# Reordering the second pass of a retention layer with a routed feed-forward: norms, evacuations, buffers and the expert gather

### What is the reference?

```python
def reference(...):
    def _L0_attn_ref(hidden_states, W_qkv, W_g, W_proj, decay):
        ...
            q, k, v = jnp.split(hidden_states @ W_qkv, [QK_DIM, 2 * QK_DIM], axis=-1)
            q = _apply_rotary(q, sin, cos, scale)
            k = _apply_rotary(k, sin, cos, 1.0 / scale)
            ...
            retention = jnp.einsum('bhtd,bhsd->bhts', q, k) * dk ** (-0.5)
            retention = retention * decay_mask[None]
            out = jnp.einsum('bhts,bhsv->bhtv', retention, v)
            ...
            normed = ((g - mu) * jax.lax.rsqrt(var + GN_EPS)).reshape(b, t, V_DIM)
            gate = jax.nn.silu(hidden_states @ W_g)
            proj_out = gate * normed @ W_proj
        ...
    def _L0_ffn_ref(x, ln_g, ..., b_up):
        ...
        z = (x - mu) * jax.lax.rsqrt(var + EPS) * ln_g + ln_b
        z_sent = jnp.mean(z, axis=1)
        z_bn = (z_sent - bn_mean) * jax.lax.rsqrt(bn_var + EPS) * bn_g + bn_b
        probs = jax.nn.softmax(z_bn @ Wr + br, axis=-1)
        idx = jnp.argmax(probs, axis=-1)
        gate = jnp.take_along_axis(probs, idx[:, None], axis=1)[:, 0]
        h = jax.nn.relu(jnp.einsum('bsd,bdh->bsh', z, W_down[idx]) + b_down[idx][:, None, :])
        y = jnp.einsum('bsh,bhd->bsd', h, W_up[idx]) + b_up[idx][:, None, :]
        return y * gate[:, None, None]

    x = L0_attn_hidden_states                       # (8, 4096, 1024) f32
    x = x + _L0_attn_ref(_layernorm(x, axis=-1), ...)
    x = x + _L0_ffn_ref(_layernorm(x, axis=-1), ...)
    return x
```

### What was edited?

It changes the order of work behind the last projection.

- VectorE norms tiles 8 to 19 and 22, 25 and 28 (before: 8 to 14, 17, 21, 25, 29). Five of them stand in the last round of the first pass, tile 13 in front of the copy of the sums, 14 to 16 in front of the logits.
- `z2` has 14 buffers instead of 10, `zt2` 18 instead of 16.
- TensorE transposes tiles 0 and 1 before the column sums, 13 tiles instead of 11 before the bias product, with two fillers instead of three; the others are spread over the groups by `TY_WITH`, all behind the first tile of a group.
- The gather of 128 rows of 1537 floats becomes two: 128 rows of 513 (down and its bias), then 66 rows of 1024 (up and its bias). `wu_bf` is written in two halves, and the first norm of ScalarE in the loop comes a group later.
- The memset of the two rows of ones goes from VectorE to GpSimd.

```diff
 T_ORDER = t_order()
 T_SEQ = {what: n for n, what in enumerate(T_ORDER)}
-Z2_DVE = [8, 9, 10, 11, 12, 13, 14, 17, 21, 25, 29]
+Z2_DVE = list(range(8, 20)) + [22, 25, 28]
 Z2_ACT = [t for t in range(NT) if t not in Z2_DVE]
 HG = [(0,), (1,)] + [(t, t + 1) for t in range(2, NT, 2)]
 HG_OF = {t: g for g, tiles in enumerate(HG) for t in tiles}
+
+
+N_PRE = 13
+TY_WITH = {0: (14,), 1: (15,), 2: (16, 17), 3: (18,), 4: (19, 20), 5: (21,), 6: (22, 23), 7: (24,),
+           8: (25, 26), 9: (27,), 10: (28, 29), 11: (30,), 12: (31,)}
...
            + [wp_sb[:, 2 * (t - 24):2 * (t - 24) + 2, :].rearrange("p k n -> p (k n)").bitcast(F32)
               for t in range(24, 28)]
            + [x_sb[t % 4][:] for t in range(28, 32)])
-    z2 = [z_sb[:], qn[:], kn[:], rt1[:], rt2[:], qr[:], ao1[:, 0:1024], ao1[:, 1024:2048], kr[0][:], kr[1][:]]
-    NZ2 = 10
+    z2 = [z_sb[:], qn[:], kn[:], rt1[:], rt2[:], qr[:], ao1[:, 0:1024], ao1[:, 1024:2048], kr[0][:], kr[1][:],
+          kT[:], sT[:], U[:, 0:1024], U[:, 1024:2048]]
+    NZ2 = 14
     zt2 = [r[:, j // 2, (j % 2) * 1024:(j % 2 + 1) * 1024] for r in (v_sb, gate, aog) for j in range(4)]
-    zt2 += [zT[0][:], zT[1][:], U[:, 0:1024], U[:, 1024:2048]]
-    NZT = 16
+    zt2 += [zT[0][:], zT[1][:], tabq[:], tabk[:], tab1[:, 0:1024], tab1[:, 1024:2048]]
+    NZT = 18
     hT = [qT[0:66, j * 256:(j + 1) * 256] for j in range(4)]
     ggT_last = [tabq[:], tabk[:]]
-    we_f = wp_sb[:, 8:12, :].rearrange("p k n -> p (k n)").bitcast(F32)[:, 0:1537]
-    wd_f = we_f[:, 0:512]
-    wu_f = we_f[0:66, 512:1537]
+    we_f = wp_sb[:, 8:12, :].rearrange("p k n -> p (k n)").bitcast(F32)
+    wd_f = we_f[:, 0:513]
+    wu_f = we_f[0:66, 1024:2048]
     wd_bf = wp_sb[:, 12, 0:512]
     wu_bf = wp_sb[:, 13, :]
...
                     ln1(i + 1)
                 if i <= NT:
                     gn(i - 1)
+                if i == NT + 1:
+                    E.wait_ge(S["o_mm"], 4 * NT)
+                    E.wait_ge(S["a2"], NT - 1)
+                    E.memset(qT[64:66, :], 1.0).then_inc(S["hones"], 1)
+                    E.wait_ge(S["hones"], 1)
                 ln2(i - 2)
             E.wait_ge(S["idx"], 1)
-            E.indirect_dma_start(out=we_f, out_offset=None, in_=d_we,
+            E.indirect_dma_start(out=wd_f, out_offset=None, in_=d_wd,
                                  in_offset=bass.IndirectOffsetOnAxis(ap=idx[:, 0:1], axis=0)
-                                 ).then_inc(S["we_in"], 16)
+                                 ).then_inc(S["wd_in"], 16)
+            E.indirect_dma_start(out=wu_f, out_offset=None, in_=d_wu,
+                                 in_offset=bass.IndirectOffsetOnAxis(ap=idx[0:66, 0:1], axis=0)
+                                 ).then_inc(S["wu_in"], 16)
...
                 for _ in range(n):
                     E.matmul(PO[0][:], ident[:], wp_sb[:, 15, 0:512], start=True, stop=True)
+
+            ty(0)
+            ty(1)
             E.wait_ge(S["ao"], 4 * NT)
-
             E.wait_ge(S["zacc"], NT - 1)
             E.wait_ge(S["ones"], 1)
             E.wait_ge(S["nsum"], 1)
             for k in range(KF):
                 E.matmul(PS[:, k:k + 1], zacc[:, k * 128:(k + 1) * 128], ones[:, 0:1], start=True, stop=True)
             E.matmul(PS[:, 8:9], ones, nsum, start=True, stop=True).then_inc(S["zs0_mm"], 1)
-            for t in range(4):
-                ty(t)
-                keep_busy(3)
+            ty(2)
+            keep_busy(3)
             E.wait_ge(S["zs0"], 1)
             E.wait_ge(S["xadd"], 2 * NT)
             E.wait_ge(S["a2r"], NT)
...
                          start=True, stop=True)
             E.wait_ge(S["a2"], NT)
             E.matmul(PS[:, 48:49], ones, na_t[:, NT - 1:NT], start=True, stop=True).then_inc(S["zs_mm"], 1)
+            ty(3)
             ty(4)
             E.wait_ge(S["zb"], 1)
             E.matmul(PS[:, 16:24], ones, lgs, start=True, stop=True).then_inc(S["lg_mm"], 1)
-            for t in range(5, 11):
-                keep_busy(3)
+            for t in range(5, N_PRE):
                 ty(t)
-            keep_busy(3)
-            E.wait_ge(S["we_in"], 16)
+                keep_busy(2)
+            E.wait_ge(S["wd_in"], 16)
             E.wait_ge(S["lg"], 1)
             for k in range(KF):
...
                 if t == HG[g][0]:
                     E.wait_ge(S["relu"], g + 1)
                 if t == 0:
-                    E.wait_ge(S["wu_bf"], 1)
                     E.wait_ge(S["hones"], 1)
                     E.wait_ge(S["ao"], 4 * NT)
                     E.wait_ge(S["st"], 4 * (NT - 1))
...
                     m = 2 * t + n
                     if m < 2:
                         E.wait_ge(S["bum"], m + 1)
+                        E.wait_ge(S["wu_bf"], m + 1)
                     if m >= 4:
                         E.wait_ge(S["y_add"], m - 3)
                     j = t - HG[g][0]
...
                              ).then_inc(S["y_mm"], 1)
             h_mm(0)
+            ty(13)
             for g, tiles in enumerate(HG):
                 if g + 1 < len(HG):
                     h_mm(g + 1)
                 for t in tiles:
                     y_mm(t)
-                    if t + 11 < NT:
-                        ty(t + 11)
+                    if t == tiles[0]:
+                        for u in TY_WITH.get(g, ()):
+                            ty(u)
...
                     E.wait_ge(S[f"xq_in{t}"], 16)
                 if t >= NZ2:
                     E.wait_ge(S["ty_mm"], t - NZ2 + 1)
-                elif t == Z2_DVE[0]:
-                    E.wait_ge(S["tq_mm"], PQK + 1)
+                elif t == 8:
                     E.wait_ge(S["tk_mm"], PQK + 1)
                     E.wait_ge(S["kv_mm"], 4 * (NT - 1))
+                elif t == 10:
+                    E.wait_ge(S["o_mm"], 4 * NT)
+                    E.wait_ge(S["st"], 4 * (NT - 1))
                 E.wait_ge(S["a2"], t + 1)
                 E.tensor_scalar(z2[t % NZ2], xs2[t], a_t[:, t:t + 1], na_t[:, t:t + 1],
                                 ALU.mult, ALU.add).then_inc(S["z2d"], 1)
...
                     ln1_apply(i + 1)
                 if i == NT:
                     logit_weights()
+                    norm2(8)
                     gn_apply(NT - 1, 0)
                     gating(NT - 1, 0)
                     gn_apply(NT - 1, 1)
                     gating(NT - 1, 1)
                 if i >= 4:
                     x_add(i - 2, 0)
+                if i == NT:
+                    norm2(9)
+                    norm2(10)
                 if i == 3:
                     state(2, 0)
                     state(2, 1)
...
                         state(i - 1, 0)
                         state(i - 1, 1)
                     gating(i - 1, 1)
+                if i == NT:
+                    norm2(11)
+                    norm2(12)
                 if i >= 4:
                     z_sum(i - 2)
                 if i < NT:
...
             E.wait_ge(S["b2t"], NT)
             E.wait_ge(S["a2"], NT - 1)
             E.bn_aggr(mv2[:], b2t[:].rearrange("p a b -> p (a b)")).then_inc(S["mv2"], 1)
+            norm2(13)
             E.wait_ge(S["zs0_mm"], 1)
             E.tensor_copy(sm[:, 16:25], PS[:, 0:9]).then_inc(S["zs0"], 1)
-            E.wait_ge(S["o_mm"], 4 * NT)
-            E.memset(qT[64:66, :], 1.0).then_inc(S["hones"], 1)
-            E.wait_ge(S["a2"], NT)
-            for t in range(8, 11):
+            for t in range(14, 17):
                 norm2(t)
             E.wait_ge(S["zs_mm"], 1)
             E.wait_ge(S["zs0"], 1)
...
             E.tensor_scalar(idx[:, 0:1], sm[:, 3:4], -128.0, cst[:, C_P128:C_P128 + 1], ALU.mult, ALU.add
                             ).then_inc(S["idx"], 1)
             E.tensor_scalar(sm[:, 2:3], sm[:, 1:2], -1.0, None, ALU.mult).then_inc(S["nmx"], 1)
+            norm2(17)
             E.wait_ge(S["ex"], 1)
             E.reduce_sum(sm[:, 4:5], sm[:, 16:24], AX.X).then_inc(S["sum"], 1)
             E.wait_ge(S["sum"], 1)
             E.reciprocal(sm[:, 5:6], sm[:, 4:5]).then_inc(S["gbc"], 1)
-            for t in range(11, 15):
-                norm2(t)
-            E.wait_ge(S["we_in"], 16)
+            norm2(18)
+            norm2(19)
+            E.wait_ge(S["wd_in"], 16)
             E.tensor_tensor(wd_bf.rearrange("p (k n) -> p k n", n=64),
-                            wd_f.rearrange("p (k n) -> p k n", n=64),
+                            wd_f[:, 0:512].rearrange("p (k n) -> p k n", n=64),
                             cst[:, C_LNG:C_LNG + 8].unsqueeze(2).broadcast_to([128, 8, 64]), ALU.mult
                             ).then_inc(S["wd_bf"], 1)
+            E.wait_ge(S["b_mm"], 1)
+            E.tensor_tensor(gb[:, 0:1], PS[0:64, 32:33], wd_f[0:64, 512:513], ALU.add
+                            ).then_inc(S["bsum"], 1)
+            E.wait_ge(S["bsum"], 1)
             E.wait_ge(S["gbc"], 1)
+            E.tensor_scalar(gb[:, 1:2], gb[:, 0:1], sm[0:64, 5:6], None, ALU.mult).then_inc(S["gb"], 1)
```

(68 more changed lines are left out.)

### What did one profiled run look like?

One profiled execution on the slowest core, in us unless ns is written; L12 is line 12 of the kernel. 1 busy time (PEld: TensorE's weight loads), 2 busy tenths in 40 slices (PEclk: granted clock), 3 DMA queues, 4 the chain that ended last, 5 costly groups with the idle time before them and its releaser, 6 DMA issues.

```text
span 1118.7 us, 20062 instructions; the slowest of 8 cores (1114.6 to 1118.7 us)
## 1 busy us (share of the span) xinstructions
PE 1065.9 (95%) x5967; PEld 547.2 (49%) x5967; DVE 737.4 (66%) x1833; ACT 416.2 (37%) x746; POOL 162.6 (15%) x256
## 2 busy tenths in 40 slices
PE   3879998999999999999999999999999999999885
PEld 1335544544454544555444445444554444555653
DVE  3346566667677766666667777666667676766566
ACT  2344433333333333333333333333333323337792
POOL 4011011111111111111111111111111111111000
PEclk9999999999999999999999999999999999999887
DMA  9999434355554443444545444444444554359368
GB/s 180 188 186 167 75 113 78 93 105 104 104 104 89 94 92 74 93 96 88 104 104 105 104 93 92 93 78 89 96 90 100 104 104 104 67 150 320 123 250 317
DMA packets 171769, 134.63 MB, mean 120 GB/s; under 512 B 146064, under 2 KB 146192, under 8 KB 169616
## 3 DMA queue, kind: packets, MB, share of 16 engines
q1 hardware_dynamic: 167904, 112.49, 42.9%
q0 software_dynamic: 3328, 20.71, 10.5%
q10 hardware_dynamic: 432, 0.14, 0.0%
HBM read 83.24 MB, written 31.46 MB: 103 GB/s over the span
## 4 chain that ended last, share of the span: by engine, by line
PE 87%; DMA 7%; DVE 2%; issue 2%; ACT 1%; POOL 1%; DVEq 0%; POOLq 0%; ACTq 0%
PE PA L481 55%; PE PA L501 19%; DMA w_sb<-wqkvg 6%; PE PO L572 2%; PE PO L558 2%; PE PO L561 2%; PE PT L511 2%; PE PS L545 1%; PE PA L756 1%; PE PA L776 1%; PE PS L756 1%; DMA wp_sb<-we_d,mask 1%; PE PO L776 0%; DMA x<-x 0%; POOL grs L390 0%
## 5 line engine op out<-in xcount | busy, mean ns | idle before, releaser
L481 PE MATMUL PA<-w_sb,zT 128*128 128x512 bf16 x2976 | 694.9, 380 | 3.2 <-DVE x L900 1.9
L481 PEld LDWEIGHTS PA<-w_sb,zT 128*128 128x128 bf16 x2976 | 288.3, 98 | 294.8 <-issue 6.0
L501 PE MATMUL PA<-wp_sb,aog 128*128 128x512 bf16 x992 | 219.3, 379 | 0.0
L1227 ACT ACTIVATE v_sb<-PA,dneg 128x256 bf16<-128x256 f32 x124 | 58.9, 475 | 331.3 <-PE PA L481 331.3
L942 DVE TENSOR_TENSOR sT<-PS,mask 128x512 bf16<-128x512 f32 x64 | 44.2, 691 | 170.0 <-PE PS L545 170.0
L501 PEld LDWEIGHTS PA<-wp_sb,aog 128*128 128x128 bf16 x992 | 97.0, 98 | 110.6
L1234 ACT ACTIVATE gate<-PA 128x512 bf16<-128x512 f32 x124 | 74.0, 597 | 141.7 <-PE PA L481 141.7
L870 DVE BATCH_NORM_STATS2 gst<-aog 128x6 f32<-128x256 bf16 x120 | 51.0, 425 | 80.5 <-ACT aog L1245 80.5
L935 DVE SCALAR_TENSOR_TENSOR U<-U,dc,PO 128x256 bf16<-128x256 bf16 x240 | 99.3, 474 | 2.0 <-PE PO L572 1.7
L1245 ACT ACTIVATE aog<-PO 128x512 bf16<-128x512 f32 x120 | 70.9, 592 | 0.8 <-PE PO L561 0.8
L885 DVE TENSOR_SCALAR aog<-aog,gmv,grs 128x256 bf16<-128x256 bf16 x240 | 64.1, 340 | 2.6 <-POOL grs L390 2.6
(11 more groups left out here) (214 smaller groups left out, 960.3 us busy)
## 6 DMA issues: line engine op xcount, KB each, us to landing
x<-x SPq DMA_DIRECT2D x29, 512.0 KB, 4.9
xp<-x SPq DMA_DIRECT2D x28, 512.0 KB, 3.6
w_sb<-wqkvg POOLq DMA_DIRECT2D x12, 1024.0 KB, 41.2
w_sb<-xp SPq DMA_DIRECT2D x24, 512.0 KB, 13.0
out<-w_sb SPq DMA_DIRECT2D x24, 512.0 KB, 3.0
tabq<-tabs SPq DMA_DIRECT2D x29, 256.0 KB, 3.9
tabk<-tabs SPq DMA_DIRECT2D x29, 256.0 KB, 4.0
wp_sb<-wproj POOLq DMA_DIRECT2D x4, 1024.0 KB, 16.9
```

Source lines behind the costliest of these rows:

```text
L481: mm = E.matmul(PA[n % 3][:], zT_of(t)[:, k * 128:(k + 1) * 128], w_sb[:, nb, k, :], start=(k == 0), stop=(k == KF - 1))
L501: mm = E.matmul(PA[n % 3][:], g, wp_sb[:, vt, h * 512:(h + 1) * 512], start=(vt == 0), stop=(vt == 15))
L1227: E.activation(v_of(t)[:, h * 256:(h + 1) * 256], PA[n % 3][:, 0:256], AF.Copy, scale=dneg[:, h:h + 1])
```

### What were the times without the change?

| what | value |
|---|---|
| median of 3 runs | 1121.15 us |
| the profiled execution, its time | 1120.25 us |
| its span on the slowest core (all: 1114.6 to 1118.7) | 1118.7 us |
| TensorE busy | 1065.9 us, 95% |
| VectorE busy | 737.4 us, 66% |
| ScalarE busy | 416.2 us, 37% |
| GpSimd busy | 162.6 us, 15% |
| share of the chain that ended last: TensorE, DMA | 87%, 7% |

### Did it help?

The edit saved 0.55% of the run time.

With the change the kernel takes 1115.64 us (median of 7 runs) against 1121.01 us; the ratio is 0.9945, 95% interval 0.9934 to 0.9955. That is 5.4 us of the 11 us that were forecast. The profiled execution spans 1114.0 us on its slowest core, against 1118.7 us.

A forecast was written before the change was run, and what follows sets the result against it. The last 90 us were taken as bound by the serial chain picking the expert, then the 32-tile loop held up by ScalarE. The last add 11 us earlier, less 0 to 2 us for stores, gave 1110 us, range 1103 to 1116.

The forecast's parts named there:

- the start of the expert loop: From the second batch of sums to the first up product: that product near 1050.3 instead of 1053.72, 3.4 us earlier.
- the loop: First up product to last add's end: 49 us against 56.5, with fewer norms and evacuations per group on ScalarE.
- the stores: Output stores after the last add, 8.4 us before: they take back perhaps 0 to 2 us of the gain.
- VectorE's new norms: Norms of 0.8 us each, placed where VectorE waited for TensorE or GpSimd: counted as costing nothing.
- two transposes and one filler fewer: On TensorE ahead of the second batch of sums: the sums, and so the index, start about 2 us earlier.
- the queue of 13 tiles: Ahead of the bias product: at about 1.05 us per evacuation, ScalarE, not the gather, may come last.
- The way to no gain that was named: Norm near the last projections waits for its tile's load, delaying the last projection several us per place; time near 1124.

### Why was the forecast in range, and what it got wrong?

The kernel became 5.4 us faster, from 1121.0 to 1115.6 us. Forecast were 1110 us with a range of 1103 to 1116, so the time lies at the upper edge: half of the forecast gain, and in range by 0.4 us, which was partly luck. The forecast had three terms: the start of the expert loop 3.4 us earlier, the loop 7.5 us shorter, 0 to 2 us given back by the stores. Two slips in its sums change little: for a group, 0.57 + 1.15 + 1.55 us makes 3.27, not 3.25, and 11 us less 0 to 2 leaves 9 to 11, not 10 to 11.

**The loop: right in size, and the cause of the gain.** Forecast was a loop of 49 us instead of 56.5, because each pair of tiles would carry one norm and 1.5 evacuations on ScalarE instead of two and two. Measured are 47.9 us, median of eight cores, against 54.9. Nearly all of the 7.0 us are VectorE's waits of over 0.3 us, which fell from 11.7 to 4.5 us. Where ScalarE sets the pace, a pair now takes 2.48 or 3.39 us instead of 4.52, and VectorE needs 2.4 us for the four adds of a pair. With the same operations packed as densely as before (two norms and two evacuations per pair, done early) a pair took 4.52 us again, VectorE's waits were 11.4 us, the loop 56.0 us and the kernel 1.0014 times the time of before: nothing was left of the gain. Part of that loop, 1.7 us on four cores and 3.4 to 4.8 us on the others, was a new wait for one norm; without it the spreading is worth 5.8 us by estimate (4.7 to 6.4 by core). Four norms given back to ScalarE, one per pair, cost only 1.5 us of loop. So the main cause is the spreading of ScalarE's work over more pairs, not the hand-over of norms to VectorE; 5.8 and 1.5 us together make up the 7.0 us within that spread. The larger buffers alone did not make the gain, since the packed loop has them too; whether the spread needs them was not tested.

**The stores: right.** After the last add 9.4 us remain instead of 8.4. On the slowest core the DMA share is 1.00 at 343 GB/s from 1090 to 1100 us, while VectorE's adds end at 1106, so the adds run ahead of the stores.

**The start: the term that was mis-sized.** Forecast were 3.4 us less between the last projection and the first up product; measured are 0.5 us less at the median (22.3 to 21.8), 1.9 us less on the best cores, and 1 us more on three cores, among them the two slowest. Two steps of the forecast failed.

First, VectorE's new norms were counted as nothing because they stood where VectorE waited. But while VectorE writes them, GpSimd's chain for the last tile slows down: its two steps take 0.67 and 1.02 us instead of 0.19 and 0.55. The forecast also counted two transposes and one filler fewer ahead of the second batch of sums; by the code it is one transpose (three instead of four behind the last projection) and nine fillers (three instead of twelve). Before, TensorE had work until 3.1 us past the end of GpSimd's second step; now it runs out of it and its products idle 0.6 to 0.8 us. So the sums begin 1.6 us earlier and not 2, and the clock pays: on three of eight cores the sums took 3.55 us instead of 1.84, and in the 10 us from their start the granted clock averaged 0.50 on these three, 0.66 on two and 0.83 on three, where before it was 0.83 on seven and 1.00 on one. With the norms moved behind that chain, GpSimd's steps took 0.19 and 0.55 us again, TensorE no longer waited, the start was 20.0 us, and the kernel took 0.9932 of the time of before; but on three cores the clock still averaged 0.66 to 0.67 over those 10 us, so the wait was not all of it. With four more filler products in TensorE's wait, and GpSimd as slow as ever, the sums took 1.84 us on all eight cores, the start 19.5 us, and the kernel 0.9923 of the time of before instead of 0.9945. Both intervals of the ratio (0.9919 to 0.9946 and 0.9910 to 0.9937) overlap that of the changed kernel (0.9934 to 0.9955), so this rests on the starts and the sums. So the price of the slow GpSimd steps was paid mostly through TensorE's clock.

The Trainium skill, SBUF — State Buffer, section "SBUF: two separate sides", says that VectorE and GpSimd share one pair of SBUF ports as an exclusive lock: a VectorE operation in a mode that uses two ports, or with two inputs in SBUF while GpSimd reads there, and a GpSimd operation block each other, and the one that starts first holds the pair for the whole instruction. By the times of the slowest core the first step agrees: it began 0.19 us into a norm and ended 0.05 us behind it. The second began 0.18 us ahead of a norm and still took 1.02 us, ending 0.03 us behind it, which the rule that the first to start keeps the ports does not give. No run here shows in which mode the norm runs.

Second, the forecast named the queue of 13 tiles in front of the bias product as a risk and put 3.4 us all the same. The smaller first gather landed 3.4 to 3.6 us behind its issue, where the whole had needed 4.9 to 6.4, but the bias product began 5.8 to 7.2 us behind the issue, because TensorE and ScalarE first had to pass transposes and evacuations at about 1 us a tile. With ten tiles ahead of it, it began 3.6 to 4.3 us behind the issue, and the kernel took 0.9917 of the time of before. With this and the fillers together the start was 18.3 us (18.1 to 18.6), 4 us less than before the change, so the forecast 3.4 us were there to be had; the kernel took 0.9913 of the time of before, which is not measurably less than with either edit alone. From the first up product to the end all variants with the spread and the norms of the changed kernel need 56.3 to 57.2 us. The split gather with the short queue was not run against one whole gather, so what the split alone is worth stays open.

**The way to no gain that was named**, a norm that waits for its tile's load, did not occur: the norms between the last projections took 0.81 us each without a wait, and the last projection ends 58.0 us behind the same sum of VectorE (near 973 us) on every core of both kernels.

**The size of the metric.** Eight cores run, and the slowest counts. Its last projection ended at 1034.6 us, 3.1 us behind the median core. It was as late already at 178.6 us (175.5 at the median), in the part of the first pass that the change does not touch; why is not known. That, and its slow clock, is why the median core gained 5.8 us of span and the slowest 4.7.

### What carries over to other kernels?

When an engine sets the pace in the first half of a loop and another in the second, spread the first one's optional work thinly over all rounds before moving it elsewhere: the same operations, in other places, were worth more here than four of them handed over. Before filling an engine's waits with work, look at which small operations of GpSimd run at that moment and who waits for them. Where TensorE would idle in a serial chain, look at its granted clock on every core before taking fillers out: here four filler products made the sums begin 0.1 us later and the start 2.3 us shorter at the median, and the slowest of many cores decides what their absence costs.

### What did the runs show of the hardware?

- One wait of TensorE, nearly the same on all cores (products idle for 0.6 to 0.8 us, weight loads for 1.05), left the sums at 1.92 us on five cores and at 3.55 us on three in one execution; in three other kernels with the same wait two, five and two of eight took 3.5 us, and one or more took 2.0 to 2.8. With the wait filled, none of sixteen did, in two kernels.
- The Trainium skill, TensorE: Matmul & The Clock Gate, section "What's actually happening", says that the clock has a half and a full level and follows how busy TensorE has recently been. The traces agree: the slow sums took 1.9 times the fast ones, and the granted clock in the 10 us from their start was 0.50 to 0.83 with the wait and, with it filled, 1.00 on seven cores of one kernel and 0.83 on the eighth.
- Two GpSimd operations on one column (128x1) were stretched from 0.19 to 0.67 us and from 0.55 to 1.02 us when a norm of VectorE (128x1024, 0.81 us) overlapped them; the norms kept their length.
